# Decay rows of the sequence half: spread over partitions by eight small DMA copies, with two exponent products side by side on TensorE

## The chip, the cores and the metric

One Trainium2 chip, one core. The metric is the device time of one execution in microseconds (us), smaller is better; the kernel before has three runs. Engines are named as in the profile: PE (TensorE; PEld is its weight load), DVE (VectorE), ACT (ScalarE), POOL (GpSimd) and SP (SyncE, which issues every DMA here).

## The reference, cut to what matters

The kernel computes two layers in turn. The first works on four images of 128x128 pixels and 128 channels: Fourier transform, a gate on the amplitudes, inverse transform, a 3x3 convolution, a layer norm. The change doesn't touch it. The second treats every image row as a sequence of 128 positions and runs a Mamba-2 block and a small feed-forward block on it. Of that block this matters:

```python
dt = softplus(dt + dt_bias)                   # one step size per position and head, 8 heads
A = -exp(A_log)
def step(h, inp):                             # along the sequence
    dA_t, dtx_t, B_t, C_t = inp               # dA = exp(dt * A), dtx = dt * x
    h = h * dA_t[:, :, None, None] + dtx_t[..., None] * B_t[:, None, None, :]
    y = einsum('bhpn,bn->bhp', h, C_t)
```

The kernel has no loop over positions. With s(t) the running sum of dt * A of a head, position u contributes to position t with the factor exp(s(t) - s(u)) for u <= t, and nothing else. So for each sequence and head there is a 128x128 matrix of these factors, multiplied by the matrix of C_t . B_u and then by dtx. The exponents s(t) - s(u) are the subject of the change.

## The kernel before, in words

The sequence half is `sequence_block`. It works through 128 quads (QUADS), each of four sequences; a sequence is 128 positions by 128 channels, one sequence is called g in the code, and half of its eight heads fill one PSUM bank of 512 columns. A software pipeline (`pipeline`, L727) runs one body for each step: in step t an engine does work of quad t (called p), t-1 (a_), t-2 (b) and t-3 (c). Every engine has its own `body`, written out by hand, and each works strictly in that order; semaphores join them. So the order around the change is that of the five bodies:

- DVE (L1438): statistics of p, `scale_x(b)`, `residual(c)`, moments, first tap of a_, then the four `weigh(b, g)` (L1388) in the order 0, 2, 3, 1 with other work between them, `gate(b)`, `exponent(a_)`, `high(a_)`, `low(a_)`, `right(a_)` (L1372), `finish(c)`, `variance(b)`.
- PE (L1126): among others `cumulate(a_)`, `project_out(b)`, `turn_x(a_)`, then `decays(a_, 2)`, `decays(a_, 0)`, `cross(a_)`, `decays(a_, 3)`, `decays(a_, 1)`, then projections of the next quad, and `mix(b)`.
- ACT (L1245): `exps(a_, g)` (L1226) in the order 2, 0, then `absolute` and `exp_dt` of p, then 3 and 1.
- POOL (L962): `add_tap`, `left(a_)` (L916), `root_y(b)`.
- SP (L883): load `zin` for the quad ahead, load `zres`, store the finished quad.

The path of the exponents is this. `exponent` writes dt * A four times over into `dta`, 128 columns wide; `cumulate` multiplies it by a triangle of ones, so that `p_cs` in PSUM holds the running sums, a row for each combination of copy, sequence and head. `high` rounds them to the short float32r type, `low` takes the rest, and both parts stand in `q`, so that no precision is lost. Then two operands are built. `right` on DVE writes 64 partitions of `rz`: each row of `q`, multiplied by an indicator of its head, for eight heads at once; the other 64 partitions of `rz` hold the indicator and never change. `left` on POOL writes 64 partitions of `l4`: the rows of `q` with a minus sign, multiplied by an indicator of the sequence, for four sequences; the other 64 are constant. `decays(x, g)` multiplies `l4[:, g]` by `rz` over all 128 partitions, in two matmuls of 512 columns (L1070), which gives s(t) - s(u) for the eight heads of sequence g, and adds a mask of -1e30 in two more (L1073). Sequences 0 and 1 use the PSUM banks 4 and 5, sequences 2 and 3 the banks 2 and 3 (D_BANK), so `decays(3)` waits for the exponentials of 2 (e_a[2]) and `decays(1)` for those of 0 (e_a[0]). `exps` takes the exponential of 1,024 columns, and `weigh` multiplies by C . B.

Of the kernel before, what the change touches and what calls it, by code (L numbers as in the profile page):

```python
# [21 lines left out]
P = 128  # L22
# [737 lines left out]
def sequence_block(nc, a, z1, out):  # L760
    ctx = ExitStack()
    with ctx:
# [3 lines left out]
        def sems(name, n):  # L766
# [18 lines left out]
        mhalf, ones = sb("mhalf", [P, 4]), sb("ones", [P, P])  # L785
        ind_h, ind_g, negm = sb("ind_h", [P, HEADS]), sb("ind_g", [P, 4]), sb("negm", [P, 1])

# [9 lines left out]
        vabs, vu, vl, vx = (sb(n, [P, HD]) for n in ("vabs", "vu", "vl", "vx"))  # L797
        dt, dta = sb("dt", [P, 2, HD]), sb("dta", [P, 2, 4, HD])
        hi4, q = sb("hi4", [P, P], FR), sb("q", [P, P], FR)
        rz, l4 = sb("rz", [P, HEADS, P], FR), sb("l4", [P, 4, P], FR)  # L800
        emat, mmat = sb("emat", [P, 4, 8 * P]), sb("mmat", [P, 4, 8 * P])
# [14 lines left out]
        p_v, p_ve, p_vr, p_cs = small[:, 0:HD], small[:, HD:2 * HD], small[:, 2 * HD:3 * HD], small[:, P:2 * P]  # L816
        p_amat, p_indh = small[:, 2 * P:2 * P + HD], small[:, 3 * P:3 * P + HEADS]

# [15 lines left out]

        st1_d, mv1_d, v_d, vu_d, vr_d, vx_d, dt_d, dta_d, hi4_d, q_d, rz_d = (
            sem(n) for n in ("st1_d", "mv1_d", "v_d", "vu_d", "vr_d", "vx_d", "dt_d", "dta_d", "hi4_d", "q_d", "rz_d"))
        rsv_d, z2_d, st2_d, mv2_d, fin_d = (
# [3 lines left out]

        r1a_p, r1_p, uc_p, u_p, l4_p, ry_p, zresb_p, r2a_p, r2_p, z2b_p, hc_p, hn_p = (
            sem(n) for n in ("r1a_p", "r1_p", "uc_p", "u_p", "l4_p", "ry_p", "zresb_p", "r2a_p", "r2_p", "z2b_p", "hc_p", "hn_p"))
        add_p, sqs_p = sems("add_p", 3), sems("sqs_p", 2)

        def col(src):
# [12 lines left out]
                 (fc2b[:, :], a["fc2_b"].partition_broadcast(P)), (ind_h[:, :], a["ind_h"]),  # L859
                 (ind_g[:, :], a["ind_g"]), (negm[:, :], a["negm"])]  # L860
        NLOADS = 16 * len(loads)
# [4 lines left out]
        @block.sync  # L866
        def _(sp):
            for dst, src in loads:
                sp.dma_start(dst, src).then_inc(win, 16)

            def load(dst, x, read, got):

                src = rows[ds(sp.snap(x.n * 4), 4)].rearrange("r w c -> w r c")
                held(sp.wait_ge, read, sp.snap(x.n - 1), QUADS)
                sp.dma_start(dst[:, x.s], src).then_inc(got[x.s], 16)

            def store(x):
                at, done = sp.snap(x.n), sp.snap(x.n + 1)
                sp.wait_ge(fin_d, done)
                sp.dma_start(out[ds(at, 1)].rearrange("o w n -> w (o n)"),  # L880
                             outb[:, x.s].rearrange("p g n -> p (g n)")).then_inc(out_done[x.s], 16)

            def body(at):  # L883
                ahead, a_, done = at(-1), at(1), at(4)
                if ahead:
                    load(zin, ahead, u_p, zin_in)
                if a_:
                    load(zres, a_, zresb_p, zres_in)
                if done:
                    store(done)  # L890

            pipeline(sp, QUADS, body)
            for s in range(2):
                sp.wait_ge(out_done[s], 16 * QUADS // 2)

        @block.gpsimd
        def _(pool):
# [18 lines left out]
            def left(x):  # L916
                pool.wait_ge(q_d, x.n + 1)
                pool.wait_ge(add_p[2], x.n + 1)
                pool.tensor_tensor(l4[64:P], q[64:P, :].bitcast(FP).unsqueeze(1).to_broadcast([64, 4, P]),
                                   ind_g[64:P, :].unsqueeze(2).to_broadcast([64, 4, P]), ALU.mult).then_inc(l4_p, 1)  # L920
                pool.wait_ge(l4_p, x.n + 1)

# [69 lines left out]
        def _(pe):  # L992
# [36 lines left out]
            def project_dt(x):  # L1029
                pe.wait_ge(ut_a, x.n + 1)  # L1030
                held(pe.wait_ge, rz_d, x.n, QUADS)
                for g in range(4):
                    mm = pe.matmul(p_v[:, HEADS * g:HEADS * (g + 1)], ut[:, g * P:(g + 1) * P], wdt[:, :], start=True, stop=True)
                mm.then_inc(dt_mm, 1)

            def cumulate(x):
                pe.wait_ge(dta_d, x.n + 1)
                pe.matmul(p_cs, dta[:, x.s].rearrange("p r n -> p (r n)"), tri[:, :], start=True, stop=True).then_inc(cs_mm, 1)

# [16 lines left out]

            def decays(x, g):
                pe.wait_ge(rz_d, x.n + 1)
                pe.wait_ge(l4_p, x.n + 1)
                if g == 0:  # L1060
                    pe.wait_ge(dtx_d[1], x.n + 1)
                    pe.wait_ge(zs_a[0], x.n + 1)
                if g == 1:
                    pe.wait_ge(e_a[0], x.n + 1)
                if g == 2:
                    held(pe.wait_ge, rsv_d, x.n, QUADS)
                if g == 3:
                    pe.wait_ge(e_a[2], x.n + 1)
# [57 lines left out]
            def body(at):  # L1126
# [41 lines left out]
        def _(act):  # L1168
# [122 lines left out]
        def _(dve):  # L1291
            dve.wait_ge(win, NLOADS)
            dve.tensor_scalar(mask_b[:, :], tri[:, :], -1.0, BIG, ALU.add, ALU.mult)
            dve.tensor_copy(ident_b[:, :], ident[:, :]).then_inc(const_d, 1)
            dve.tensor_copy(p_indh, ind_h[:, :]).then_inc(const_d, 1)
            dve.wait_ge(a_ready, 1)
            dve.tensor_scalar(four(p_amat), aexp[:, :].unsqueeze(1).to_broadcast([P, 4, HEADS]), -1.0, None,
                              ALU.mult).then_inc(const_d, 1)
# [4 lines left out]
            dve.wait_ge(const_a, 2)  # L1303

# [53 lines left out]
            def exponent(x):  # L1358
                dve.wait_ge(dt_d, x.n + 1)
                dve.tensor_tensor(dta[:, x.s], dt[:, x.s, :].unsqueeze(1).to_broadcast([P, 4, HD]),  # L1360
                                  p_amat.unsqueeze(1).to_broadcast([P, 4, HD]), ALU.mult).then_inc(dta_d, 1)

# [75 lines left out]
            def body(at):  # L1438
# [103 lines left out]
```

## Time and profile before

| | |
|---|---|
| device time, three runs | 4198.48, 4199.24 (median), 4202.61 us |
| profiled execution: span | 4200.9 us |
| profiled execution: time around the span | no row of its own; its span lies among the three runs |
| sequence half | from about 1672 us to the end |
| one step of it, in the steady part | 19.25 us |

The page is of one profiled execution. Its first part gives the busy time of each engine over the whole span, its second the same in 40 slices; both mix the two halves, so a step of the sequence half has to be looked at by itself. The trace can be asked for the busy time in chosen stretches, for the waits (which engine waited for which, summed over a stretch), for the timeline (instructions in order of time) and for the DMAs. In the steady part of the sequence half the granted TensorE clock is 1.00, its upper level of 2.4 GHz.

### The profile page before, as it was taken

To read this page: it belongs to the slowest core of one execution; us is meant where nothing else is said; L and a number is where in the kernel's file an instruction comes from. 1 tells how busy PE (TensorE), PEld (TensorE's weight loads), DVE (VectorE), ACT (ScalarE), POOL (GpSimd) and SP (SyncE) were. 2 spreads that over 40 slices of the span, in tenths; PEclk is the share of its full clock that TensorE was granted. 3 is DMA by queue.
4 is the path that set the end of the run, shared out by engine and by line. 5 is a ranking of instruction groups with operands and counts; after the bars stand their busy time and mean duration, and the time that the engine had idled before them with its cause. 6 is when DMAs were issued, how large, how long until landed. Compare 5 with 4: busy or idle time off the path is not lost. (4 is left out here: it accounts for less than half of the span.)

```text
span 4200.9 us, 93784 instructions
## 1 busy us (share of the span) xinstructions
PE 3889.3 (93%) x31687; PEld 2885.8 (69%) x31687; DVE 3461.5 (82%) x8772; ACT 3147.3 (75%) x4936; POOL 2587.3 (62%) x2713
## 2 busy tenths in 40 slices
PE   7998899899989995799999999999999999999998
PEld 4688578758875884466666666666666666666665
DVE  4568547754776485699999999999999999999997
ACT  4445534553555254799999999999999999999997
POOL 0036103610460056588888888888888888888886
PEclk9999999999999997899999999999999999999999
DMA  2013201400140022111111111111111111111110
GB/s 92 1 52 117 75 1 64 157 22 12 64 162 6 12 74 83 41 43 40 39 43 37 45 37 44 39 42 40 42 40 39 43 37 45 37 44 39 42 40 26
DMA packets 214857, 205.85 MB, mean 49 GB/s; under 512 B 14368, under 2 KB 149152, under 8 KB 214688
## 3 DMA queue, kind: packets, MB, share of 16 engines
q1 hardware_dynamic: 214688, 203.60, 14.8%
q8 instruction: 105, 1.72, 0.2%
q14 instruction: 64, 0.52, 0.0%
HBM read 136.45 MB, written 67.11 MB: 48 GB/s over the span
## 5 line engine op out<-in xcount | busy, mean ns | idle before, releaser
L1388 DVE TENSOR_TENSOR g_mmat<-g_emat,g_ps 128x1024 f32<-128x1024 f32 x512 | 618.0, 1208 | 2.5 <-ACT g_emat L1228 2.5
L1228 ACT ACTIVATE g_emat<-g_ps 128x1024 f32<-128x1024 f32 x512 | 496.2, 1021 | 88.6 <-PE g_ps L1073 87.1
L1331 DVE SCALAR_TENSOR_TENSOR g_acc<-g_ps,g_conv_w,g_acc 128x504 f32<-128x504 f32 (+1 forms) x768 | 558.2, 727 | 1.8 <-ACT g_tap L1196 1.8
L914 POOL TENSOR_TENSOR g_acc<-g_acc,g_tap 128x508 f32<-128x508 f32 x384 | 488.5, 1272 | 17.4 <-DVE g_acc L1331 4.7
L654 POOL MEMSET f_s_hi<- 128x192 f32 x4 | 1.0, 258 | 759.1 <-PE f_ps L345 759.1
L1070 PE MATMUL g_ps<-g_rz,g_l 128*128 128x512 f32 x1024 | 393.3, 465 | 0.6 <-ACT g_emat L1228 0.6
L229 PE MATMUL f_ps<-f_s_hi,f_wf_hi 128*128 128x256 f32 x1152 | 360.7, 313 | 4.9 <-DVE f_s_lo L489 4.9
L424 ACT ACTIVATE f_s_hi<-f_ps 128x384 fp32r<-128x384 f32 x256 | 125.6, 491 | 270.3 <-PE f_ps L217 265.2
L230 PE MATMUL f_ps<-f_s_lo,f_wf_hi 128*128 128x256 f32 x1152 | 326.7, 284 | 0.0
L231 PE MATMUL f_ps<-f_s_hi,f_wf_lo 128*128 128x256 f32 x1152 | 326.3, 283 | 0.0
L672 POOL TENSOR_TENSOR f_zout<-f_zout,f_gamma 128x512 f32<-128x512 f32 x128 | 163.9, 1280 | 240.1 <-ACT f_zout L444 239.6
L1073 PE MATMUL g_ps<-g_mask_b,g_ident_b 128*128 128x512 bf16 x1024 | 310.9, 385 | 0.0
L1027 PE MATMUL g_ps<-g_ut,g_wz 128*128 128x512 f32 x512 | 272.0, 613 | 42.0 <-DVE g_ygt L1404 42.0
L1191 ACT ACTIVATE g_acc<-g_ps,g_conv_b,g_conv_w 128x512 f32<-128x512 f32 x384 | 295.5, 769 | 3.4 <-PE g_ps L1016 3.4
L1087 PEld LDWEIGHTS g_ps<-g_mmat,g_dtx 128*32 128x32 f32 x8192 | 208.5, 110 | 120.1 <-issue 120.1
L217 PE MATMUL f_ps<-f_idft_h,f_inv 128*128 128x192 f32 x1024 | 220.6, 341 | 63.7 <-DVE f_s_lo L489 56.6
L932 POOL TENSOR_TENSOR g_r<-g_r,g_mhalf 128x4 f32<-128x4 f32 x256 | 265.4, 1037 | 21.3
L1087 PE MATMUL g_ps<-g_mmat,g_dtx 128*32 128x128 f32 x8192 | 277.3, 276 | 0.8 <-issue 0.8
L954 POOL TENSOR_TENSOR g_zresb<-g_zres,g_ffb 128x512 f32<-128x512 f32 x128 | 163.4, 1277 | 168.8 <-DVE g_z L1416 168.7
L1016 PE MATMUL g_ps<-g_ut,g_wx 128*128 128x512 f32 x512 | 264.1, 598 | 1.7 <-ACT g_ut L1185 1.7
L1196 ACT ACTIVATE g_tap<-g_ps,g_conv_w 128x512 f32<-128x512 f32 x384 | 259.1, 675 | 0.0
L1105 PE MATMUL g_ps<-g_wc,g_ygt 128*128 128x128 f32 x2048 | 250.0, 276 | 1.5 <-DVE g_ygt L1404 1.5
(193 smaller groups left out, 12354.5 us busy)
## 6 DMA issues: line engine op xcount, KB each, us to landing
f_xt<-in_x_cols SPq DMA_DIRECT2D x32, 1024.0 KB, 10.7
f_xres<-in_x SPq DMA_DIRECT2D x128, 256.0 KB, 2.7
z<-f_zout SPq DMA_DIRECT2D x128, 256.0 KB, 2.0
g_zin<-z SPq DMA_DIRECT2D x128, 256.0 KB, 2.7
g_zres<-z SPq DMA_DIRECT2D x128, 256.0 KB, 2.9
out<-g_outb SPq DMA_DIRECT2D x128, 256.0 KB, 2.0
f_wf_raw<-in_w_f SPq DMA_DIRECT2D x1, 576.0 KB, 7.2
g_wx<-in_in_proj_t SPq DMA_DIRECT2D x1, 192.0 KB, 2.3
```

Of the source, the lines that this page charges most:

```text
L229: pe.matmul(out, wf_hi[:, p, x, :], hi, start=(x == 0), stop=False)
L230: pe.matmul(out, wf_hi[:, p, x, :], lo, start=False, stop=False)
L231: mm = pe.matmul(out, wf_lo[:, p, x, :], hi, start=False, stop=(x == 2))
L914: pool.tensor_tensor(acc[:, j, :, 1:], acc[:, j, :, 1:], tap1[:, j, :, 0:P - 1], ALU.add).then_inc(add_p[j], 1)
L1027: pe.matmul(ps[:, Z_BANK[j], :], wz[:, j * P:(j + 1) * P], ut[:, :], start=True, stop=True).then_inc(pz_mm[j], 1)
L1070: pe.matmul(four(ps[:, D_BANK[g] + half, :]), l4[:, g, :], rz[:, 4 * half:4 * half + 4, :], start=True, stop=False)
L1073: mm = pe.matmul(four(ps[:, D_BANK[g] + half, :]), ident_b[:, :], mask_b[:, :].unsqueeze(1).to_broadcast([P, 4, P]), start=False, stop=True)
L1087: mm = pe.matmul(ps[low:low + HEADDIM, Y_BANK[pair], at + j * P:at + (j + 1) * P], dtx[:, pair, at + HEADDIM * h:at + HEADDIM * (h + 1)], ...
L1191: act.activation(acc[:, j], four(ps[:, X_BANK[j] if j < 2 else BC_BANK, :]), ACT.Identity, bias=conv_b[:, j:j + 1], scale=conv_w[:, j, 3:4 ...
L1228: act.activation(emat[:, g, :].rearrange("p (b n) -> p b n", b=2), ps[:, D_BANK[g]:D_BANK[g] + 2, :], ACT.Exp).then_inc(e_a[g], 1)
L1331: dve.scalar_tensor_tensor(out=acc[:, j, :, k:], in0=four(ps[:, bank, :])[:, :, 0:P - k], scalar=conv_w[:, j, 3 - k:4 - k], in1=acc[:, j, ...
L1388: dve.tensor_tensor(mmat[:, g, :].rearrange("p (h n) -> p h n", h=HEADS), emat[:, g, :].rearrange("p (h n) -> p h n", h=HEADS), ps[:, CB, ...
```

## The change

It lays out the exponent rows anew. Each sequence gets 32 partitions of its own: 8 rows of `q` with the high parts, 8 indicator rows, 8 rows with the low parts, 8 indicator rows. The product for one sequence then needs a contraction over its 32 partitions only, and the products of two sequences stand in different rows of the PE array.

- `right` on DVE is removed. In its place SP copies, for each head h, the eight rows h, h+16, ... of `q` into the place of head h in the same rows of `rz` (`spread`): eight copies of 4 KB for each quad. All other places of `rz` are constant.
- `left` on POOL is one operation of 128x128 into `lrow`, where it was 64x512 into `l4`.
- `decays` has two turns instead of four calls: turn 0 for the sequences 2 and 0, turn 1 for 3 and 1. In a turn the products alternate between the two sequences, then the masks do. Turn 1 waits for both e_a[2] and e_a[0]. In the mask matmuls the stationary and the moving operand are exchanged.
- SP's body has the store first, then the two loads, then `spread`; and SP waits for the constants (const_a) before the first load of a quad.
- The tables, `exponent`, the constants and ACT's filling of `rz` follow the new layout.

```diff
@@ sync (SP)
+            sp.wait_ge(const_a, 1)
...
+            def spread(x):
+                sp.wait_ge(q_d, x.n + 1)
+                held(sp.wait_ge, d_mm[1], x.n, QUADS)
+                for h in range(HEADS):
+                    sp.dma_start(rz[h:P:16, h, :].bitcast(FP), q[h:P:16, :].bitcast(FP)).then_inc(rz_in[2 * x.s + h // 4], 16)
...
                 ahead, a_, done = at(-1), at(1), at(4)
+                if done:
+                    store(done)
                 if ahead:
                     load(zin, ahead, u_p, zin_in)
                 if a_:
                     load(zres, a_, zresb_p, zres_in)
-                if done:
-                    store(done)
+                    spread(a_)
@@ gpsimd (POOL), left
-                pool.tensor_tensor(l4[64:P], q[64:P, :].bitcast(FP).unsqueeze(1).to_broadcast([64, 4, P]),
-                                   ind_g[64:P, :].unsqueeze(2).to_broadcast([64, 4, P]), ALU.mult).then_inc(l4_p, 1)
-                pool.wait_ge(l4_p, x.n + 1)
+                held(pool.wait_ge, d_mm[1], x.n, QUADS)
+                pool.sem_inc(waited)
+                pool.tensor_scalar(lrow[:, :], q[:, :].bitcast(FP), own[:, 0:1], own[:, 1:2], ALU.mult, ALU.add).then_inc(lrow_p, 1)
@@ tensor (PE), project_dt
-                held(pe.wait_ge, rz_d, x.n, QUADS)
+                held(pe.wait_ge, q_d, x.n, QUADS)
@@ tensor (PE), decays
-            def decays(x, g):
-                pe.wait_ge(rz_d, x.n + 1)
-                pe.wait_ge(l4_p, x.n + 1)
...
+            def decays(x, turn):
+                one, two = 2 + turn, turn
+                if turn == 0:
+                    for half in range(2):
+                        pe.wait_ge(rz_in[2 * x.s + half], x.half * 64 + 64)
+                    pe.wait_ge(lrow_p, x.n + 1)
+                    held(pe.wait_ge, rsv_d, x.n, QUADS)
                     pe.wait_ge(dtx_d[1], x.n + 1)
                     pe.wait_ge(zs_a[0], x.n + 1)
-                if g == 1:
+                else:
+                    pe.wait_ge(e_a[2], x.n + 1)
                     pe.wait_ge(e_a[0], x.n + 1)
...
                 for half in range(2):
-                    pe.matmul(four(ps[:, D_BANK[g] + half, :]), l4[:, g, :], rz[:, 4 * half:4 * half + 4, :],
-                              start=True, stop=False)
+                    for g in (one, two):
+                        rows = slice(32 * g, 32 * g + 32)
+                        pe.matmul(four(ps[:, D_BANK[g] + half, :]), lrow[rows, :], rz[rows, 4 * half:4 * half + 4, :],
+                                  start=True, stop=False)
                 for half in range(2):
-                    mm = pe.matmul(four(ps[:, D_BANK[g] + half, :]), ident_b[:, :],
-                                   mask_b[:, :].unsqueeze(1).to_broadcast([P, 4, P]), start=False, stop=True)
-                mm.then_inc(d_mm[g], 1)
+                    for g in (one, two):
+                        mm = pe.matmul(four(ps[:, D_BANK[g] + half, :]), mask_b[:, :],
+                                       ident_b[:, :].unsqueeze(1).to_broadcast([P, 4, P]), start=False, stop=True)
+                        if half == 1:
+                            mm.then_inc(d_mm[g], 1)
@@ tensor (PE), body
-                    decays(a_, 2)
                     decays(a_, 0)
                     cross(a_)
-                    decays(a_, 3)
                     decays(a_, 1)
@@ scalar (ACT), constants
-            act.activation(rz[64:P, :, :], ind_h[64:P, :].unsqueeze(2).to_broadcast([64, HEADS, P]),
-                           ACT.Copy).then_inc(const_a, 1)
-            act.activation(l4[0:64, :, :], ind_g[0:64, :].unsqueeze(2).to_broadcast([64, 4, P]),
-                           ACT.Copy).then_inc(const_a, 1)
+            act.activation(rz[:, :, :], ind_h[:, :].unsqueeze(2).to_broadcast([P, HEADS, P]), ACT.Copy).then_inc(const_a, 1)
@@ vector (DVE)
-            def right(x):
-                dve.wait_ge(q_d, x.n + 1)
-                dve.tensor_tensor(rz[0:64], q[0:64, :].bitcast(FP).unsqueeze(1).to_broadcast([64, HEADS, P]),
-                                  p_indh[0:64, :].unsqueeze(2).to_broadcast([64, HEADS, P]), ALU.mult).then_inc(rz_d, 1)
...
                     low(a_)
-                    right(a_)
```

## Rows read from the trace of the kernel before

**Rows 1.** The page: its head, and busy us (share of span) of each engine.

```profile
span 4200.9 us, 93784 instructions
PE 3889.3 (93%) x31687; PEld 2885.8 (69%) x31687; DVE 3461.5 (82%) x8772; ACT 3147.3 (75%) x4936; POOL 2587.3 (62%) x2713
```

**Rows 2.** One step: stretch, length, busy PE, PEld, DVE, ACT, POOL; clock; DMA.

```profile
2983.96:3003.21 19.25, 18.93 (x158) 13.02 (x158) 18.85 (x51) 18.40 (x28) 16.32 (x18) 1.00 0.13 41
```

**Rows 3.** Waits, 2000 to 4000 us: total, times, longest (three of the rows).

```profile
ACT g_emat L1228 <- PE g_ps L1073: 70.8, 104, 0.7
...
PE g_ps L1027 <- DVE g_ygt L1404: 33.6, 104, 0.3
...
DVE g_z L1416 <- issue: 6.1, 37, 0.2
```

**Rows 4.** Timeline of one step, DVE: start us, duration us, line, operation, tiles.

```profile
2987.83 0.34 DVE L1369 SCALAR_TENSOR_TENSOR g_q<-g_hi,g_negm,g_ps 128x128 fp32r<-128x128 f32 x1
2988.20 1.21 DVE L1374 TENSOR_TENSOR g_rz<-g_q,g_ps 64x1024 fp32r<-64x1024 f32 x1
2989.34 0.67 DVE L1436 TENSOR_TENSOR g_outb<-g_ps,g_z2b 128x512 f32<-128x512 f32 x1
...
2995.31 1.21 DVE L1388 TENSOR_TENSOR g_mmat<-g_emat,g_ps 128x1024 f32<-128x1024 f32 x1
...
3007.08 0.34 DVE L1369 SCALAR_TENSOR_TENSOR g_q<-g_hi,g_negm,g_ps 128x128 fp32r<-128x128 f32 x1
```

**Rows 5.** The same step, PE and ACT: exponent products, masks, exponentials, next projection.

```profile
2991.77 0.71 PE L1070 MATMUL g_ps<-g_rz,g_l 128*128 128x512 f32 x2
...
2993.13 1.94 ACT L1228 ACTIVATE g_emat<-g_ps 128x1024 f32<-128x1024 f32 x2
...
2994.86 0.73 PE L1070 MATMUL g_ps<-g_rz,g_l 128*128 128x512 f32 x2
...
2995.43 0.61 PE L1073 MATMUL g_ps<-g_mask_b,g_ident_b 128*128 128x512 bf16 x2
...
2996.07 1.94 ACT L1228 ACTIVATE g_emat<-g_ps 128x1024 f32<-128x1024 f32 x2 [0.68 <-PE g_ps L1073]
...
2996.79 1.02 PE L1016 MATMUL g_ps<-g_ut,g_wx 128*128 128x512 f32 x2
```

**Rows 6.** The same step: POOL's result and the SP load that waits for it.

```profile
3002.21 1.04 POOL L940 TENSOR_TENSOR g_u<-g_uc,g_r 128x512 f32<-128x512 f32 x1
...
3003.43 0.37 SPq L875 DMA_DIRECT2D g_zin<-z  x1
```

**Rows 7.** Timeline of SP: first and last two of 28 constant loads.

```profile
1672.62 0.34 SPq L869 DMA_DIRECT2D g_ident<-in_ident  x1
...
1685.21 0.43 SPq L869 DMA_DIRECT2D g_ind_g<-in_ind_g  x1
1685.69 0.43 SPq L869 DMA_DIRECT2D g_negm<-in_negm  x1
```

**Rows 8.** DMA issues: tiles, queue, count, KB each, us from issue to landing.

```profile
z<-f_zout SPq DMA_DIRECT2D x128, 256.0 KB, 2.0
g_zin<-z SPq DMA_DIRECT2D x128, 256.0 KB, 2.7
...
g_ident<-in_ident SPq DMA_DIRECT2D x1, 64.0 KB, 1.7
...
g_negm<-in_negm SPq DMA_DIRECT2D x1, 0.5 KB, 2.4
```

**Rows 9.** Start of the sequence half: ACT's fill of rz, DVE's first statistics.

```profile
1695.00 1.05 ACT L1178 ACTIVATE g_rz<-g_ind_h 64x1024 fp32r<-64x1024 f32 x1
...
1696.83 0.87 DVE L1307 BATCH_NORM_STATS2 g_st<-g_zin 128x6 f32<-128x128 f32 x4 [5.34 <-issue]
```

**Rows 10.** The line of low: durations in ns, first and last start.

```profile
L1369 DVE SCALAR_TENSOR_TENSOR g_q<-g_hi,g_negm,g_ps x128: 334/339/343, 1716.8 to 4162.2; 128x128 fp32r<-128x128 f32 x128
```

**Rows 11.** Timeline of the same step, POOL: the operation of left.

```profile
2989.41 1.04 POOL L919 TENSOR_TENSOR g_l<-g_q,g_ind_g 64x512 fp32r<-64x512 f32 x1
```

More of the change, by code:

```diff
@@ L785, in sequence_block @@
         mhalf, ones = sb("mhalf", [P, 4]), sb("ones", [P, P])
-        ind_h, ind_g, negm = sb("ind_h", [P, HEADS]), sb("ind_g", [P, 4]), sb("negm", [P, 1])
+        ind_h, negm, own = sb("ind_h", [P, HEADS]), sb("negm", [P, 1]), sb("own", [P, 2])
         zin, zres, outb = (sb(n, [P, 2, 4, P]) for n in ("zin", "zres", "outb"))
@@ L797, in sequence_block @@
         vabs, vu, vl, vx = (sb(n, [P, HD]) for n in ("vabs", "vu", "vl", "vx"))
-        dt, dta = sb("dt", [P, 2, HD]), sb("dta", [P, 2, 4, HD])
+        dt, dta = sb("dt", [P, 2, HD]), sb("dta", [P, 2, P])
         hi4, q = sb("hi4", [P, P], FR), sb("q", [P, P], FR)
-        rz, l4 = sb("rz", [P, HEADS, P], FR), sb("l4", [P, 4, P], FR)
+        rz, lrow = sb("rz", [P, HEADS, P], FR), sb("lrow", [P, P], FR)
         emat, mmat = sb("emat", [P, 4, 8 * P]), sb("mmat", [P, 4, 8 * P])
@@ L816, in sequence_block @@
         p_v, p_ve, p_vr, p_cs = small[:, 0:HD], small[:, HD:2 * HD], small[:, 2 * HD:3 * HD], small[:, P:2 * P]
-        p_amat, p_indh = small[:, 2 * P:2 * P + HD], small[:, 3 * P:3 * P + HEADS]
+        p_amat = small[:, 2 * P:2 * P + HD]
         waited = sem("waited")
@@ L833, in sequence_block @@
             sems("tap_a", 3), sems("tap1_a", 3), sems("xs_a", 2), sems("zs_a", 2), sems("e_a", 4), sems("sq_a", 2))
-        st1_d, mv1_d, v_d, vu_d, vr_d, vx_d, dt_d, dta_d, hi4_d, q_d, rz_d = (
-            sem(n) for n in ("st1_d", "mv1_d", "v_d", "vu_d", "vr_d", "vx_d", "dt_d", "dta_d", "hi4_d", "q_d", "rz_d"))
+        st1_d, mv1_d, v_d, vu_d, vr_d, vx_d, dt_d, dta_d, hi4_d, q_d = (
+            sem(n) for n in ("st1_d", "mv1_d", "v_d", "vu_d", "vr_d", "vx_d", "dt_d", "dta_d", "hi4_d", "q_d"))
+        rz_in = sems("rz_in", 4)
         rsv_d, z2_d, st2_d, mv2_d, fin_d = (
@@ L840, in sequence_block @@
             sems("conv_d", 3), sems("dtx_d", 2), sems("m_d", 4), sems("gate_d", 2), sems("skip_d", 2))
-        r1a_p, r1_p, uc_p, u_p, l4_p, ry_p, zresb_p, r2a_p, r2_p, z2b_p, hc_p, hn_p = (
-            sem(n) for n in ("r1a_p", "r1_p", "uc_p", "u_p", "l4_p", "ry_p", "zresb_p", "r2a_p", "r2_p", "z2b_p", "hc_p", "hn_p"))
+        r1a_p, r1_p, uc_p, u_p, lrow_p, ry_p, zresb_p, r2a_p, r2_p, z2b_p, hc_p, hn_p = (
+            sem(n) for n in ("r1a_p", "r1_p", "uc_p", "u_p", "lrow_p", "ry_p", "zresb_p", "r2a_p", "r2_p", "z2b_p", "hc_p", "hn_p"))
         add_p, sqs_p = sems("add_p", 3), sems("sqs_p", 2)
@@ L859, in sequence_block @@
                  (fc2b[:, :], a["fc2_b"].partition_broadcast(P)), (ind_h[:, :], a["ind_h"]),
-                 (ind_g[:, :], a["ind_g"]), (negm[:, :], a["negm"])]
+                 (own[:, :], a["own"]), (negm[:, :], a["negm"])]
         NLOADS = 16 * len(loads)
@@ L1003, in _ @@
             pe.wait_ge(const_d, 3)
-            pe.wait_ge(const_a, 2)
+            pe.wait_ge(const_a, 1)
             def turn_u(x):
@@ L1037, in cumulate @@
                 pe.wait_ge(dta_d, x.n + 1)
-                pe.matmul(p_cs, dta[:, x.s].rearrange("p r n -> p (r n)"), tri[:, :], start=True, stop=True).then_inc(cs_mm, 1)
+                pe.matmul(p_cs, dta[:, x.s, :], tri[:, :], start=True, stop=True).then_inc(cs_mm, 1)
             def cross(x):
@@ L1292, in _ @@
             dve.wait_ge(win, NLOADS)
-            dve.tensor_scalar(mask_b[:, :], tri[:, :], -1.0, BIG, ALU.add, ALU.mult)
-            dve.tensor_copy(ident_b[:, :], ident[:, :]).then_inc(const_d, 1)
-            dve.tensor_copy(p_indh, ind_h[:, :]).then_inc(const_d, 1)
+            dve.tensor_tensor(mask_b[:, :], ident[:, :], tri[:, :], ALU.subtract).then_inc(const_d, 1)
+            dve.tensor_scalar(ident_b[:, :], ident[:, :], BIG, None, ALU.mult).then_inc(const_d, 1)
             dve.wait_ge(a_ready, 1)
-            dve.tensor_scalar(four(p_amat), aexp[:, :].unsqueeze(1).to_broadcast([P, 4, HEADS]), -1.0, None,
-                              ALU.mult).then_inc(const_d, 1)
+            signed = p_amat.rearrange("p (r u h) -> p r u h", r=2, u=2)
+            for u, sign in ((0, -1.0), (1, 1.0)):
+                ins = dve.tensor_scalar(signed[:, :, u, :], aexp[:, :].unsqueeze(1).to_broadcast([P, 2, HEADS]), sign, None, ALU.mult)
+            ins.then_inc(const_d, 1)
             dve.wait_ge(vrs_ready, 2)
@@ L1302, in _ @@
             dve.wait_ge(const_d, 3)
-            dve.wait_ge(const_a, 2)
+            dve.wait_ge(const_a, 1)
             def stats(src, st, st_sem):
@@ L1359, in exponent @@
                 dve.wait_ge(dt_d, x.n + 1)
-                dve.tensor_tensor(dta[:, x.s], dt[:, x.s, :].unsqueeze(1).to_broadcast([P, 4, HD]),
-                                  p_amat.unsqueeze(1).to_broadcast([P, 4, HD]), ALU.mult).then_inc(dta_d, 1)
+                dve.tensor_tensor(dta[:, x.s, :].rearrange("p (g n h) -> p g n h", g=4, n=4),
+                                  four(dt[:, x.s, :]).unsqueeze(2).to_broadcast([P, 4, 4, HEADS]),
+                                  four(p_amat).unsqueeze(1).to_broadcast([P, 4, 4, HEADS]), ALU.mult).then_inc(dta_d, 1)
             def high(x):
@@ L1501, in step_tables @@
     f = lambda m: np.ascontiguousarray(m, dtype=np.float32)
-    sign = np.where(p < 64, 1.0, -1.0)[:, None]
+    here = (p % 16 // 8)[:, None]
     return {"tri": f(np.triu(np.ones((P, P)))),
-            "ind_h": f(p[:, None] % HEADS == np.arange(HEADS)),
-            "ind_g": f(sign * (p[:, None] % 32 // HEADS == np.arange(4))),
-            "negm": f(-(p[:, None] // 32 % 2))}
+            "ind_h": f(here * (p[:, None] % HEADS == np.arange(HEADS))),
+            "own": f(np.concatenate([here, 1 - here], axis=1)),
+            "negm": f(-(p[:, None] // 16 % 2))}
 def kernel(**inputs):
```

5 lines of the change are left out of this document (removed).

## The prediction

> **What bounds the kernel now.** Only the sequence half is touched, so I read that stage alone. The page gives PE 93% and DVE 82% of the span [rows 1], averages over two halves. In the sequence half a step takes 19.25 us, and in it PE is busy 18.93, DVE 18.85 and ACT 18.40 us [rows 2]: busy shares don't decide. The waits do [rows 3]. Over 104 steps PE waits 33.6 us for DVE's gate (0.32 a step), ACT waits 70.8 us for PE's masks (0.68 a step, always at the third exponential), and the most that DVE waits for is 6.1 us in all. So DVE sets the step: PE waits for it, and ACT waits for PE. The queues are in order, so the rest is arithmetic on one step of the timeline [rows 4, 5].
>
> One loop matters. `low` of a quad ends at 2987.83 + 0.34 = 2988.17. `right` follows (1.21 us), then DVE's other work, and at 2995.31 the first `weigh`, which needs the exponentials made from that very `low`: 7.14 us later. From that `weigh` to the end of the next `low`, 3007.42, are 12.11 us in which DVE only works. 7.14 + 12.11 = 19.25, the whole step. The reader is to see that `low`, exponent product, exponentials, `weigh`, next `low` closes on itself in one step; the software pipeline gives it no slack beyond what DVE does in those 7.14 us.
>
> **The change, part by part.** `right` goes: DVE has 7.14 - 1.21 = 5.93 us of work between `low` and the first `weigh`. In its place eight copies on SP's queue carry `q` into `rz`. If `rz` is ready a time L after `low`, and `weigh` can start a time D after that, the step is 12.11 + the larger of 5.93 and L + D. It breaks even at L + D = 7.14.
>
> L has three terms.
> - Wake: from the end of POOL's `norm_u` (3002.21 + 1.04 = 3003.25) to SP's load at 3003.43, 0.18 us [rows 6].
> - Issue: the trace has no copy of eight partitions. The nearest rows are the constant loads, issued with no wait between them: 28 of them start from 1672.62 to 1685.69 us, 13.07 / 27 = 0.48 apart, whether 64 KB (g_ident) or 0.5 KB (g_negm) is moved [rows 7, 8], and each keeps the queue 0.43 us. The copies have fixed addresses and stand in one row too, so I take 0.475: the eighth starts 7 x 0.475 = 3.33 us after the first (7 x 0.43 = 3.01 at the low end).
> - Landing: loads and stores land 1.7 to 2.4 us after issue [rows 8]. Stores from SBUF take 2.0; 512-byte rows into SBUF, which these copies have too, 1.7. I take 1.8 and keep 1.7 and 2.4 as ends. No row shows SBUF to SBUF, so less is possible; that goes to the first rival.
>
> L = 0.18 + 3.33 + 1.80 = 5.31 us; ends 4.89 and 5.91.
>
> A rule of the Trainium skill would make the issue term small: "DMA: Bandwidth & Descriptors", section "Issuing engines are not separate DMA queues", says that the sequencer's time to initiate a DMA is usually small beside the DMA itself. By it eight copies would cost about one landing, L = 0.18 + 1.80 = 2.0 us, and the first rival's time would come out; the trace here speaks against it, since eight issues at 0.475 us outlast a landing.
>
> D, from `rz` ready: PE's wake 0.05 (an estimate: ACT follows the end of PE's mask at 2996.04 by 0.03 us [rows 5], SP follows POOL by 0.18). Then, before, from the first product of `decays(3)` (2994.86) to ACT's start (2996.07) are 1.21 us for two products and two masks [rows 5]. Eight such matmuls, 2994.86 to 2996.79, take 0.24 each. In the new order the two products of a half run side by side and count as one, and d_mm[2] rises after three masks, not two: 1.21 + 0.24 = 1.45. If products don't run side by side, 2 x 0.24 more. Then exps(2) and exps(0), 1.94, and DVE's wake, 0.05. D = 3.49, or 3.97.
>
> Sum: the step is 12.11 + 5.31 + 3.49 = 20.91, 1.66 us longer. `low` runs 128 times, from 1716.8 to 4162.2 us [rows 10], so 127 steps: +211 us.
>
> Once only: SP now waits for const_a ahead of the first quad's load. ACT's fill of `rz` ends at 1695.00 + 1.05 = 1696.05; + 0.18 + 2.7 for the load [rows 8, 9] puts the first statistics at 1698.9, not 1696.83: +2 us.
>
> The span of the profiled execution is 4200.9 us [rows 1]; no row shows time around it, and the runs, 4198.48 to 4202.61 us with the median 4199.24, lie on both sides. 4200.9 + 213 = 4414, less 1.7 for the median: **4412 us**, 5.1% more.
>
> Edits that I cost at nothing:
> - The eight saved product slots on PE, 4 x 0.24 = 0.96 us a step: PE will wait at `decays` for `rz`. Before, it came there at 2991.77, 3.60 us after `low`; now `rz` comes at 5.31. Queued behind that wait are `cross`, the second turn, project_x, project_bc, project_z, turn_h and `mix`. After the second turn's wait for e_a[0] they take 0.05 + 6 x 0.24 + what they took before, and `mix` comes as long after `weigh` as it did.
> - `left` on POOL: 1.04 us before, ending 2990.45, 2.28 us after `low` [rows 11]. Now one 128x128 operation; even as long as the old one it ends 3 us ahead of `rz`. The copies are its cover.
> - SP's new order: store, zin and zres come ahead of `spread`, so no long transfer stands before the copies. The store behind a `spread` leaves SP about 4.0 us after `low`, when `finish` ended 1.84 after it [rows 4]: 2 us late, out of a double buffer that is written again two steps on. zin and zres follow and are read a step later.
> - `spread`'s and `left`'s waits for d_mm[1] of the quad before, long done; project_dt's wait for q_d, which comes earlier than rz_d; `exponent`, of the same 128x128; the swapped mask operands, of the same shape; the constants.
>
> **The rivals.**
> 1. The copies are cheap (issue or landing much shorter): then ACT's own chain rules. Both products of turn 1 now wait for e_a[0], where decays(3) waited for e_a[2] alone. Before, exps(3) began 2996.07 - 2995.07 = 1.00 us after exps(0) ended; now it can't before 0.05 + 1.45 = 1.50. ACT is continuous otherwise (18.40 busy, 0.68 of the idle there), so the step is 19.25 + 0.50 = 19.75: + 63 + 2, **4265 us**. It decides where L is under 19.75 - 12.11 - 3.49 = 4.15. For it: no row for copies so small. Against: every fixed-address issue in a row took over 0.4.
> 2. Faster: PE is the bound, as 18.93 of 19.25 us says, and it gets its product slots back. That needs `rz` there when PE arrives: L under 3.60. Then the step falls by up to 0.96, but not below ACT's 18.40 busy and the 0.16 of its idle that is no wait for PE: 18.56, -0.69 x 127 + 2 = -86 us, **4114 us**. For it: PE's wait is the shortest of the three engines' idle times. Against: that wait is for DVE, seven issues alone take 3.0 us, and rival 1's wait on ACT would have to be absent too.
> 3. The change doesn't do what it says: products don't run side by side. D = 3.97, +61 us: **4473 us**. With landings at 2.4 as well, 4549. For it: no row shows two products with different rows of the array at once. Against: the two of a half take different rows of the array and write different banks.
>
> **How the numbers follow.** Forecast 0.62, rival 1 0.16, rival 3 0.08, rival 2 0.10, and 0.04 for a stop within 0.2% (8.4 us, about what a measurement of this kernel can tell from no change), where the terms happen to cancel. Forecast, rivals 1 and 3 are slower: 0.86. The unknown terms alone give 12.11 + 4.89 + 3.49 (step 20.49, 4359 us) to 4549. The range takes in rival 1 with some margin and leaves out rival 2, the cancelling and the far end of rival 3: 4240 to 4510.
>
> **What would show it.** Right: on DVE a new idle time of about 2.9 us a step ahead of the first `weigh`, put down to the exponentials; PE's wait ahead of `decays` put down to a DMA into `rz`; eight SP issues 0.4 to 0.5 us apart after each `low`; ACT waiting at exps(2), and longer than 0.68 at exps(3); the step near 20.9 us, with 12.1 from `weigh` to `low` as before. Wrong: a step under 19.25, or PE waiting for nothing at `decays`; issues under 0.3 us apart; landings under 1 us; products starting one slot after another, which would be rival 3. If DVE waits elsewhere than at `weigh`, the loop is not the one I read.

## The result and the profile after

The changed kernel takes 4797.77 us, the median of 4 runs (4796.81 to 4801.21), beside 4200.92 (4198.48 to 4203.39) for the kernel before on the same chip: 1.1418 times as long, 95% interval 1.1402 to 1.1434. The forecast was 4412 us, in a range that ended at 4510. Slower was right; of the 597 us more, it held 213.

The page of the changed kernel: its head, the busy time of each engine, and the granted TensorE clock in 40 slices.

```profile
span 4796.4 us, 94736 instructions
...
PE 4224.8 (88%) x31687; PEld 2987.5 (62%) x31687; DVE 3377.7 (70%) x8644; ACT 3167.5 (66%) x4935; POOL 2504.0 (52%) x2713
...
PEclk9999999999999878888888888888888888888888
```

Against [rows 1], DVE, ACT and POOL have less work than before or hardly more, yet their shares fell by about ten points each. PE has as many matmuls as before (x31687) and 336 us more busy time. The last row says why: in the sequence half, the last 25 of the 40 slices, the clock stands at 8 tenths throughout.

The waits of the changed kernel from 2000 to 4400 us, in which are about 100 steps: total us, times, longest us.

```profile
ACT g_emat L1236 <- PE g_ps L1085: 461.8, 200, 2.5
DVE g_mmat L1393 <- ACT g_emat L1236: 305.9, 200, 2.4
PE g_ps L1081 <- issue: 99.9, 50, 2.0
PE g_ps L1081 <- DMA g_rz<-g_q: 99.1, 50, 2.0
```

Where [rows 3] had PE 0.32 us a step behind DVE and DVE behind nobody, now PE stands 2.0 us in every step ahead of the first products. (Half of them are named "issue"; it is the same wait, which the profile puts down to the DMA in the other 50.) ACT then waits twice a step, 4.6 us together, and DVE 3.1.

One step of the changed kernel, SP, DVE, PE and ACT, in order of start: start us, duration us.

```profile
3009.93 0.34 DVE L1379 SCALAR_TENSOR_TENSOR g_q<-g_hi,g_negm,g_ps 128x128 fp32r<-128x128 f32 x1
...
3010.30 4.83 SPq L883 DMA_DIRECT2D g_rz<-g_q  x8
...
3016.27 0.73 PE L1081 MATMUL g_ps<-g_rz,g_lrow 32*128 32x512 f32 x4 [1.97 <-DMA g_rz<-g_q]
3016.93 1.04 PE L1085 MATMUL g_ps<-g_ident_b,g_mask_b 128*128 128x512 bf16 x4
...
3019.83 1.22 DVE L1393 TENSOR_TENSOR g_mmat<-g_emat,g_ps 128x1024 f32<-128x1024 f32 x1 [2.24 <-ACT g_emat L1236]
...
3019.87 1.22 PE L1081 MATMUL g_ps<-g_rz,g_lrow 32*128 32x512 f32 x4 [0.38 <-ACT g_emat L1236]
3021.03 1.89 PE L1085 MATMUL g_ps<-g_ident_b,g_mask_b 128*128 128x512 bf16 x4
...
3022.52 1.94 ACT L1236 ACTIVATE g_emat<-g_ps 128x1024 f32<-128x1024 f32 x2 [2.47 <-PE g_ps L1085]
...
3022.70 1.91 PE L1025 MATMUL g_ps<-g_ut,g_wx 128*128 128x512 f32 x2
...
3033.82 0.34 DVE L1379 SCALAR_TENSOR_TENSOR g_q<-g_hi,g_negm,g_ps 128x128 fp32r<-128x128 f32 x1
```

From `low` to `low` are 23.89 us, 4.64 more than in [rows 4]; times 127 that is 589 of the 597. The loop that the prediction drew can be read off: `low` ends at 3010.27, the products start at 3016.27 (L = 6.00), the first `weigh` at 3019.83 (D = 3.56), the next `low` ends at 3034.16 (14.33 later). What wasn't foreseen is in the last PE rows: the same four masks take 1.04 us in the first turn and 1.89 in the second, and the two matmuls of project_x 1.91, where [rows 5] had 1.02.

The same step in windows of the changed kernel: stretch, length, then busy us (instructions) of PE, PEld, DVE, ACT, POOL; granted clock; DMA share; GB/s.

```profile
3014.00:3015.00 1.00, 0.29 (x3) 0.06 (x1) 1.00 (x6) 0.98 (x2) 0.00 (x0) 1.00 0.02 5
3015.00:3016.00 1.00, 0.00 (x0) 0.00 (x0) 1.00 (x9) 0.66 (x1) 0.97 (x1) 1.00 0.03 8
...
3018.00:3019.00 1.00, 1.00 (x7) 1.00 (x8) 0.00 (x0) 1.00 (x2) 1.00 (x2) 0.73 1.12 336
3019.00:3020.00 1.00, 0.62 (x5) 0.36 (x3) 0.17 (x1) 0.97 (x3) 0.85 (x2) 0.50 0.41 120
...
3024.00:3025.00 1.00, 1.00 (x2) 0.34 (x1) 0.87 (x1) 0.80 (x2) 0.86 (x2) 0.50 0.00 0
3025.00:3026.00 1.00, 1.00 (x3) 0.39 (x2) 0.41 (x3) 0.64 (x3) 1.00 (x2) 0.86 0.00 0
```

PE has nothing to do from 3014.30 to 3016.27, waits for the copies, works on, and some two microseconds later, at about 3018.5, the granted clock falls from 1.00 to 0.50, that is from 2.4 to 1.2 GHz; it is back at about 3025.3. The steps repeat this (from 2000 to 2200 us the granted clock is 0.86 on the mean), so some 6.8 us of each run at the lower level.

### The profile page after: what moved, and what is told of

It is laid out like the page before. It is cut to its first block and busy times, and to the rows that moved or that the text cites. A ratio compares the mean times of both kernels' runs of the same rounds, so it can differ in the third digit from the quotient of the medians.

```text
span 4796.4 us, 94736 instructions
## 1 busy us (share of the span) xinstructions
PE 4224.8 (88%) x31687; PEld 2987.5 (62%) x31687; DVE 3377.7 (70%) x8644; ACT 3167.5 (66%) x4935; POOL 2504.0 (52%) x2713
## 5 line engine op out<-in xcount | busy, mean ns | idle before, releaser
L918 POOL TENSOR_TENSOR g_sqs<-g_sq 128x256 f32<-128x256 f32 x256 | 186.8, 730 | 659.6 <-ACT g_sq L1241 659.6
L1081 PE MATMUL g_ps<-g_rz,g_lrow 32*128 32x512 f32 x1024 | 251.1, 570 | 301.0 <-issue 135.3
L1025 PE MATMUL g_ps<-g_ut,g_wx 128*128 128x512 f32 x512 | 377.9, 831 | 1.7 <-ACT g_ut L1193 1.7
L1085 PE MATMUL g_ps<-g_ident_b,g_mask_b 128*128 128x512 bf16 x1024 | 376.9, 507 | 0.0
L1081 PEld LDWEIGHTS g_ps<-g_rz,g_lrow 32*128 32x128 f32 x1024 | 109.8, 246 | 361.7 <-issue 361.7
```

The source lines that it names most:

```text
L1025: pe.matmul(ps[:, X_BANK[j], :], wx[:, j * P:(j + 1) * P], ut[:, :], start=True, stop=True).then_inc(px_mm[j], 1)
L1081: pe.matmul(four(ps[:, D_BANK[g] + half, :]), lrow[rows, :], rz[rows, 4 * half:4 * half + 4, :], start=True, stop=False)
L1085: mm = pe.matmul(four(ps[:, D_BANK[g] + half, :]), mask_b[:, :], ident_b[:, :].unsqueeze(1).to_broadcast([P, 4, P]), start=False, stop=True)
```

## The experiments

Two theories stood at first. A: the copies make PE wait, the wait brings the clock down, and the clock costs the part that the forecast lacked. B: the clock falls because the products now use 32 rows of the array, whatever PE waits for.

**PE kept busy while it waits.** Nine mask matmuls into a bank that is free at that point fill the wait.

```diff
                 if turn == 0:
-                    for half in range(2):
-                        pe.wait_ge(rz_in[2 * x.s + half], x.half * 64 + 64)
-                    pe.wait_ge(lrow_p, x.n + 1)
                     held(pe.wait_ge, rsv_d, x.n, QUADS)
...
+                    for n in range(9):
+                        pe.matmul(four(ps[:, D_BANK[2], :]), mask_b[:, :],
+                                  ident_b[:, :].unsqueeze(1).to_broadcast([P, 4, P]), start=True, stop=True)
+                    for half in range(2):
+                        pe.wait_ge(rz_in[2 * x.s + half], x.half * 64 + 64)
+                    pe.wait_ge(lrow_p, x.n + 1)
```

> The changed kernel, but PE runs nine matmuls of 128x512 into the bank that turn 0 overwrites next, ahead of its wait for rz. They fill about 1.9 us in which PE had nothing to do. Theory A (the wait for rz idles PE for 2.0 us, the granted clock falls for it, and the half-speed second turn then stretches the stretch from weigh to low from 12.1 to 14.3 us): the clock stays at 1.00, exps(3) starts about 1.5 us after exps(0) ends (2.8 in the changed kernel), the step falls from 23.9 to about 21.7 us, 4500 to 4530 us in all. Theory B (the products over 32 of 128 rows are what lowers the clock, or what is slow): they are still there, so the step stays near 23.9, 4790 us.

Measured: 4540.77 us, 257 less, with nine useless matmuls more in each step, and 11 us above the range that theory A gave. A step with the filler, PE, DVE and ACT:

```profile
3015.36 2.11 PE L1073 MATMUL g_ps<-g_ident_b,g_mask_b 128*128 128x512 bf16 x9
3017.46 0.73 PE L1084 MATMUL g_ps<-g_rz,g_lrow 32*128 32x512 f32 x4
...
3021.02 1.22 DVE L1396 TENSOR_TENSOR g_mmat<-g_emat,g_ps 128x1024 f32<-128x1024 f32 x1 [2.37 <-ACT g_emat L1239]
...
3022.59 1.94 ACT L1239 ACTIVATE g_emat<-g_ps 128x1024 f32<-128x1024 f32 x2 [1.34 <-PE g_ps L1088]
...
3032.99 0.34 DVE L1382 SCALAR_TENSOR_TENSOR g_q<-g_hi,g_negm,g_ps 128x128 fp32r<-128x128 f32 x1
```

The clock, two stretches of the sequence half with the filler:

```profile
2000.00:2200.00 200.00, 190.38 (x1548) 122.33 (x1545) 164.05 (x438) 167.74 (x247) 142.20 (x155) 1.00 0.12 37
3000.00:3200.00 200.00, 190.25 (x1512) 121.20 (x1511) 164.21 (x437) 167.10 (x246) 144.25 (x158) 1.00 0.12 37
```

The 32-row products are all there, and the clock is 1.00: B falls, since with the wait filled these products don't bring the clock down here. That they play no part beside a wait isn't shown: no kernel had such a wait beside products over all 128 rows. The `low` before this one started at 3011.10, so the step is 21.89, with L = 6.02, D = 3.56, and 12.31 from `weigh` (3021.02) to the end of `low` (3033.33). The fall of the clock is worth 23.89 - 21.89 = 2.00 us a step.

**Half the copies, and none.** In one kernel only heads 0 to 3 are copied and waited for; in the other `spread` and PE's wait for it are gone.

```diff
-                for h in range(HEADS):
+                for h in range(4):
                     sp.dma_start(rz[h:P:16, h, :].bitcast(FP), q[h:P:16, :].bitcast(FP)).then_inc(rz_in[2 * x.s + h // 4], 16)
...
-                    for half in range(2):
+                    for half in range(1):
                         pe.wait_ge(rz_in[2 * x.s + half], x.half * 64 + 64)
```

> Leaves out four of the eight copies (heads 4 to 7 get a decay of 1), and PE waits for the first half of rz only. Theory A: L falls by four issues of 0.61 us, from 6.0 to 3.6 us, so PE hardly waits for rz, the clock stays at 1.00, and the step falls under 20 us: the larger of the loop, 12.1 + 4.0 + 3.6 = 19.7, and ACT's chain, which waits for the second turn, 19.75; about 4265 us. If the time of a copy is landing and not issue, L stays above 5 and the step above 21 us, 4420 us or more. Theory B: the clock stays low, step above 21 us.

> Leaves out all eight copies and the wait for them (every decay is 1). What is left is the new layout on PE, ACT and POOL, without right on DVE. Theory A with ACT's chain (both products of the second turn wait for e_a[0]): ACT is now the bound, exps(3) starts 1.5 us after exps(0) ends, step 19.5 to 19.8 us, 4240 to 4270 us: slower than before although DVE has 1.2 us less to do. Rival: DVE or PE set the step, and it falls to 18.0 to 18.6 us, 4040 to 4120 us.

Measured: 4288.05 and 4288.10 us, steps 19.91 and 19.89: about 20 us above what theory A gave, far from the rivals' times. With four copies, SP and PE:

```profile
3012.47 2.43 SPq L883 DMA_DIRECT2D g_rz<-g_q  x4
...
3016.48 0.73 PE L1081 MATMUL g_ps<-g_rz,g_lrow 32*128 32x512 f32 x4
```

PE comes to the products 4.0 us after `low` and finds four copies landed: they are hidden whole. Eight take 6.0, the 2.0 that PE stood still. So the copies' own wait is worth 21.89 - 19.89 = 2.00 us a step. And the floor under it isn't the time of before: 19.89 is still 0.64 over 19.25. Without copies, waits from 2000 us to the end, in which each came 115 times:

```profile
ACT g_emat L1227 <- PE g_ps L1076: 153.8, 115, 1.7
DVE g_rsv L1405 <- PE g_ps L1101: 110.8, 115, 2.4
```

ACT waits 1.34 us at the third exponential, where [rows 3] had 0.68: both products of the second turn now wait for e_a[0].

**The second turn split.** Without copies, sequence 3 waits for e_a[2] and sequence 1 for e_a[0], each alone, as before the change.

```diff
-                one, two = 2 + turn, turn
+                groups = ((2, 0), (3,), (1,))[turn]
...
-                    pe.wait_ge(e_a[2], x.n + 1)
-                    pe.wait_ge(e_a[0], x.n + 1)
+                    pe.wait_ge(e_a[2 if turn == 1 else 0], x.n + 1)
```

> As the kernel without copies (every decay is 1), but the second turn is split: sequence 3 waits for e_a[2] alone, sequence 1 for e_a[0]. ACT's chain: exps(3) no longer waits for exps(0), ACT's wait for it falls to 0.1 to 0.4 us, step 18.6 to 18.9 us, 4115 to 4155 us. If the wait for e_a[0] does not matter, the time is that of the kernel without copies or, with two products more in a row on PE, longer.

Measured: 4234.36 us, step 19.47: missed on the high side, though ACT's wait fell as meant (0.35, 0.23 and 0.17 in three places). So the split takes back 0.42 of the 0.64. PE shows where more was lost, in the split second turn:

```profile
3013.74 0.73 PE L1071 MATMUL g_ps<-g_rz,g_lrow 32*128 32x512 f32 x2
3014.40 0.61 PE L1075 MATMUL g_ps<-g_ident_b,g_mask_b 128*128 128x512 bf16 x2
...
3016.04 1.02 PE L1018 MATMUL g_ps<-g_ut,g_wx 128*128 128x512 f32 x2
```

Two 32-row products alone take 0.66 us up to their masks, as long as four side by side (3016.27 to 3016.93 above). The eight matmuls of the two split parts take 2.30 us (3013.74 to 3016.04), where eight full ones took 1.93 in [rows 5]. The first turn saves as much: its eight take 1.63 us and took 2.00 before. So PE gains nothing over the step and is busy 196.2 of 200 us, about as long as before the change.

**The copies earlier.** All copies stay. On DVE exponent goes ahead of both gates, high and low ahead of the second; on PE cumulate goes ahead of the second mix, and ffn2 gets one more wait. So `low` comes early enough.

```diff
                     step_size(a_)
+                    exponent(a_)
                 if b:
                     gate(b, 1)
                 if a_:
+                    high(a_)
                     taps(a_, 1, 3)
-                    exponent(a_)
+                    low(a_)
...
+                if a_:
+                    cumulate(a_)
                 if b:
                     mix(b, 0)
```

> The changed kernel with the exponents made earlier: on DVE exponent follows step_size, and high and low come ahead of the second gate and of the last two taps; on PE cumulate comes ahead of the second mix. All eight copies stay. If the loop weigh, low, copies, decays, exponentials, weigh is what costs the time, and the copies' 6.0 us are no cost in themselves: from weigh to low 9.2 us instead of 12.1, the loop sums to 9.2 + 6.0 + 3.6 = 18.8, PE no longer waits for rz, the clock is 1.00, and the next bound shows, which the kernel without copies had: about 19.9 to 20.4 us a step, 4285 to 4350 us. If the copies cost by something else (ports, traffic on SBUF), the time stays above 4450.

> As the early kernel, and the second turn is split as in the kernel without copies and split, and turn 0 works on the first four heads as soon as their copies have landed. The loop over the copies then sums to about 18.1 us and ACT no longer waits for exps(0). What stays is the chain gate, project_out, sums, variance and DVE's order back to gate, 19.5 us in the split kernel without copies, with gate(0) about 0.5 us later: 19.5 to 20.0 us, 4235 to 4300 us, not under the kernel before. If DVE's own work were the bound, 18.0 to 18.6 us, 4050 to 4120 us.

> The early order of the changed kernel (exponent, high and low moved ahead of the gates on DVE, cumulate earlier on PE) together with the second turn split in two, sequence 3 waiting for e_a[2] and sequence 1 for e_a[0]; the two half-loads of rz are still waited for together, so products and masks aren't alternated by half. Nothing is left out. The early order alone took 4330.11 us (step 20.21) with ACT waiting 1.3 us at the third exponential. If that wait sets the step, the split removes most of it, as it did without copies (19.89 to 19.47): a step of 19.5 to 19.9, 4240 to 4290 us, still not below the kernel before. If instead PE's work sets it (the order that alternated halves had PE busy 398 of 400 us at 20.34), the step stays at 20.2 to 20.4, 4330 to 4360 us. A time under 4195 would say that the change can pay after all.

Measured: the early order alone 4330.11 us (step 20.21), with the split and the alternation by half 4360.60 (20.34), with the split only 4305.96 (20.04). In the early order alone:

```profile
3013.93 4.83 SPq L883 DMA_DIRECT2D g_rz<-g_q  x8
...
3021.03 0.73 PE L1081 MATMUL g_ps<-g_rz,g_lrow 32*128 32x512 f32 x4
```

PE no longer waits for `rz`, the clock is 1.00, and 468 of the 597 us are gone with every decay still computed; the time is inside the range expected. That speaks for A a second time: with the wait for the copies gone, the clock stays up. The second kernel missed its 19.5 to 20.0 because PE became the bound, 398 of 400 us busy:

```profile
3016.22 0.49 PE L1080 MATMUL g_ps<-g_rz,g_lrow 32*128 32x512 f32 x1
3016.64 0.39 PE L1083 MATMUL g_ps<-g_ident_b,g_mask_b 128*128 128x512 bf16 x1
3016.96 0.50 PE L1080 MATMUL g_ps<-g_rz,g_lrow 32*128 32x512 f32 x1
```

Products and masks in turn cost 0.42 and 0.32 us each; eight of them go from 3016.22 to 3019.11, 2.89, where [rows 5] had 1.93 for eight full ones. The Trainium skill, "TensorEngine Tiling (Array Packing)", Key Properties, says that changing the tiling mode drains the engine. The trace fits that: alternating costs (2.89 - 1.93) / 8 = 0.12 us an instruction here, and with products and masks in pairs, in the third kernel, the same eight take 2.29; that draining is the whole of it isn't shown.

The second kernel also shows that a wait is not the only thing that brings the clock down. Its clock falls nine times after 2000 us, about every 13 steps, for some 3 us, though PE was busy without a gap in the 9 us before. One of these places, in windows as above:

```profile
2115.00:2116.00 1.00, 1.00 (x4) 0.30 (x3) 1.00 (x1) 0.47 (x2) 1.00 (x2) 1.00 0.00 0
2116.00:2117.00 1.00, 1.00 (x4) 0.34 (x4) 1.00 (x3) 0.69 (x1) 0.86 (x2) 0.71 0.00 0
2117.00:2118.00 1.00, 1.00 (x3) 0.59 (x3) 1.00 (x3) 0.41 (x1) 0.92 (x3) 0.50 0.00 0
```

Before it, from 2111.05 on, PE alternated 32-row products with masks, `cross` between them. That step takes 21.93 us, not 20.34 to 20.38. The early order alone and the third kernel, with the same products in fours and in pairs, show no such fall. What in this work brings it about wasn't tested.

The third kernel, without the alternation, came out between its two expectations (4240 to 4290 and 4330 to 4360): the split helps by 21 us (105 us over the kernel before beside it, against 127), PE is busy 195.9 of 200 us, ACT still waits 0.73 us a step, and DVE 1.0 for PE's sums. Which of these rings is the longest there I can't say from these runs.

**Starting on half the copies.** In the changed kernel, the first turn starts when four copies have landed. The edit also makes products and masks alternate by half in both turns.

```diff
                 for half in range(2):
+                    if turn == 0:
+                        pe.wait_ge(rz_in[2 * x.s + half], x.half * 64 + 64)
                     for g in (one, two):
...
-                for half in range(2):
                     for g in (one, two):
...
```

> The changed kernel, but turn 0 does products and masks of the first four heads when their copies have landed, then those of the other four. The loop loses 0.75 us behind the last copy. PE's idle time of 2.0 us is cut in two, about 1.1 us at most in one piece. If the clock stays at 1.00 then: 12.1 to 12.3 + 6.0 + 2.8 = 21.0 us a step, about 4425 us. If it still falls each step: 23.1 us, about 4700 us.

Measured: 4791.61 us, worse than both. PE and the clock in one step:

```profile
3008.76 0.49 PE L1081 MATMUL g_ps<-g_rz,g_lrow 32*128 32x512 f32 x2 [0.89 <-DMA g_rz<-g_q]
...
3011.70 0.79 PE L1081 MATMUL g_ps<-g_rz,g_lrow 32*128 32x512 f32 x2 [0.82 <-ACT g_emat L1235]
...
3014.94 1.91 PE L1025 MATMUL g_ps<-g_ut,g_wx 128*128 128x512 f32 x2
```

```profile
3011.00:3012.00 1.00, 0.30 (x2) 0.31 (x2) 0.34 (x1) 0.84 (x3) 1.00 (x2) 0.65 0.99 295
...
3013.00:3018.00 5.00, 5.00 (x10) 2.04 (x9) 3.16 (x6) 2.83 (x4) 4.78 (x7) 0.50 0.00 0
```

PE's idle time is now in two pieces, 0.89 and 0.82 us, and the clock falls all the same, at about 3011.3, within the second piece. (The filler kernel also has the piece of 0.82, alone, and keeps its clock.) D fell to 2.90. But the second turn, at half clock here as in the changed kernel, now alternates products and masks, and its eight matmuls take 3.24 us (3011.70 to 3014.94), not 2.83 (3019.87 to 3022.70). ACT waits 2.88 us at exps(3), not 2.47, and from `weigh` to the end of the next `low` it is 15.03 us, not 14.33. What D gained is lost again, and the step stays 23.88. That the two steps agree to 0.01 us is not explained by these parts.

**What sets the step of the kernel before.** One kernel is the kernel before without `right`; the other executes `right` twice, the first time into a tile nobody reads.

```diff
-                    right(a_)
```

> The kernel before, without right (rz is zero, every decay is 1); nothing else is changed. If DVE's own work sets the step, it falls by right's 1.2 us to 18.0, 4045 us. If DVE then waits for PE's sums ahead of variance, as in the kernels without copies, and PE's 18.9 us are the next bound: 18.9 to 19.1 us, 4155 to 4185 us: the most that taking right off DVE could bring.

> The kernel before, in which DVE executes right twice (the first time into a tile that nobody reads): 1.2 us more of DVE's work a step, on the way from low to the exponent products. Taking right away from the kernel before brought nothing (4203.62 beside 4203.49 us). If DVE's own work sets the step, or is as long as the ring through PE that took its place, it costs 1.1 to 1.25 us a step: 4340 to 4362 us. If the loop of the prediction from low to weigh had slack of its own and PE's ring alone set the step, DVE's slack would take most of it: a step under 19.6, below 4250 us.

Measured: 4203.62 us without it (4203.49 for the kernel before beside it), above both times expected, and 4308.52 with two (4200.49 beside it). Waits from 2000 to 4400 us without `right`:

```profile
DVE g_rsv L1404 <- PE g_ps L1097: 82.2, 114, 2.4
...
DVE g_st L1307 <- issue: 29.5, 55, 0.5
```

The 1.2 us of `right` turn into DVE's waits, about 0.7 of them for PE's sums, and the step stays 19.27. Twice, it costs 108 us, 0.85 a step of the 1.13 that it adds to DVE, and DVE is then busy 197.0 of 200 us. This lies between the two expectations (4340 to 4362, or below 4250): DVE had about 0.28 us of slack a step. So in the kernel before two rings are nearly equally long: DVE's own work, and gate on DVE, projections and sums on PE, back to DVE. Shortening DVE's alone brought nothing, and lengthening it cost almost at once. That the other ring is the one named is read from the waits; it wasn't changed by itself.

No version of the changed kernel that computes every decay beat the kernel before; the best, 4305.96, is 2.5% slower than 4200.49.

## Why the prediction was wrong

A step is 4.64 us longer: 0.64 for the new products and their turns without any copies (no copies against before: 4288.10 - 4206.91 = 81 us in all), of which the split takes back 0.42; 2.00 for PE's wait for the copies (filler against no copies, 253 us) and 2.00 for the clock (changed kernel against filler, 257 us). That makes 591 of 597; the kernel before ran 6 us longer on the chip of those runs, 4206.91 us.

**The step that failed** is the stretch from `weigh` to the next `low`, "12.11 us in which DVE only works", together with the edit costed at nothing, that "PE will wait at `decays` for `rz`". The forecast foresaw the wait and priced only what is late behind it at full clock. In this kernel the wait has a second price: the clock falls behind it (with the wait filled it doesn't), in a stretch in which the wait doesn't lie. At half clock PE feeds ACT late, and ACT feeds DVE late: in the step of which rows are shown above, DVE waits 0.72 us at the third `weigh`, 0.71 ahead of vx, 0.38 ahead of a tap, and the stretch takes 14.33. With the clock held up it takes 12.31. The step came out 2.98 us over the forecast 20.91, and 2.22 of them are this stretch, 0.69 are L and 0.07 are D. No rival named the clock, so the range could not hold the result.

The trace of before had rows that warned, in its first half, which the prediction didn't read. There PE sits idle for 6.01 us ahead of this transpose:

```profile
419.21 1.12 PE L239 MATMUL f_ps<-f_ident,f_conv_y 128*128 128x128 f32 x4 [6.01 <-DVE f_ysum L522]
```

and these are windows of the kernel before around it (columns as above):

```profile
415.00:416.00 1.00, 0.00 (x0) 0.00 (x0) 1.00 (x2) 0.00 (x0) 0.97 (x1) 1.00 0.91 315
...
417.00:418.00 1.00, 0.00 (x0) 0.00 (x0) 0.97 (x3) 0.00 (x0) 1.00 (x2) 0.50 0.66 190
```

They show an idle PE losing its clock, though not that 1.97 us a step would do it; a rival "the wait costs the clock" with the price of PE's work at half speed was there to be drawn.

**L** was 6.00, not 5.31. The issue term failed: eight copies start 0.61 us apart ((4.83 - 0.56) / 7), not 0.475, which makes 4.27 in place of the predicted 3.33. The constant loads of [rows 7] were the nearest rows, but not near enough (nor do all of them keep the queue 0.43 us: the 64 KB one has 0.34). Landing, with PE's wake, took 1.70 (from 3014.57 to 3016.27; 1.80 was taken, 1.7 to 2.4 the ends), SP's wake 0.03, not 0.18. The rule that the prediction cites from the Trainium skill, "DMA: Bandwidth & Descriptors", section "Issuing engines are not separate DMA queues", is that the time to issue a DMA is usually small beside the DMA itself. These copies are not the usual case: each takes 0.61 us of issue beside 1.70 up to its use, and eight in a row take 4.27.

**D** was right: 3.56 for 3.49. Products do run side by side, four in 0.66 us, so rival 3 falls.

**The sum** itself was right at full clock: 12.31 + 6.02 + 3.56 = 21.89, the filler's step; of the 0.98 over the forecast 20.91, 0.71 are L.

**Rival 1** described the floor: 19.75 predicted where the copies cost nothing, 19.89 measured, and its mechanism, ACT waiting for turn 1 at exps(3), is what the trace shows. **Rival 2** needed L under 3.60 and rival 1's wait gone. With both (split, no copies) the step was 19.47, not 18.56: what the first turn saves is lost in the split ones, since two 32-row products alone take as long as four.

**The premise** "DVE sets the step" was half the truth: the removal of `right` brought nothing, and the two kernels without copies (4288.10 and 4234.36 us) were no faster than the kernel before either. It did no harm to the sum, because the copies' loop became longer than both rings.

**The rest:** `left` takes 0.45 us where 1.04 was allowed, and no wait of the step shown is put down to the store, the loads or `lrow`; the one-off 2 us can't be told from the spread of the runs.

## What to carry to other kernels

Before a wait is put on the busiest engine of a stage at full clock, price it twice: what is late behind it, and what the engine's work costs if the wait brings its clock down. Useless matmuls in the wait are a cheap test, and got back 257 us here. Where two rings of engines are nearly equally long, take the work out of one and see whether the step moves at all, before paying for its removal elsewhere.

## What the runs showed of the hardware that was not expected

- Behind a PE wait of 1.97 us in each 23.89 us step the granted clock went from 1.00 to 0.50, about 2 us after the wait had ended, and stayed there for some 6.8 us, with PE at work for most of it. It also fell where PE stood 0.89 us and, after 2.1 us of work, 0.82 more, within that second piece; the filler kernel, with the 0.82 alone, kept 1.00.
- In the kernel that alternates 32-row products and full masks in all turns and has no wait for the copies, the clock fell to 0.50 about every 13 steps, for some 3 us, with PE busy throughout the 9 us before.
- A copy of 4 KB between tiles keeps SP's queue 0.557 us (median of 1024) and the next starts 0.61 after its start; the loads in [rows 7] keep it 0.34 and 0.43.
- Two products of 32 rows alone take 0.66 us to the masks behind them, four side by side the same.
